# Reordering the head of a one-core recommendation-tower kernel and fusing its selection steps

**Trace summary.** One profiled execution on the slowest core, in us unless ns is written; L12 is line 12 of the kernel. 1 busy time (PEld: TensorE's weight loads), 2 busy tenths in 40 slices (PEclk: granted clock), 3 DMA queues, 4 the chain that ended last, 5 costly groups with the idle time before them and its releaser, 6 DMA issues.

```text
span 1314.0 us, 22890 instructions
## 1 busy us (share of the span) xinstructions
PE 1260.3 (96%) x6027; PEld 1029.3 (78%) x6027; DVE 1160.9 (88%) x3682; ACT 816.3 (62%) x2502; POOL 975.9 (74%) x965
## 2 busy tenths in 40 slices
PE   3699999999999999999999999999999999999998
PEld 3466776788878888788887888878887888878886
DVE  7699999999889988999889998899989998899970
ACT  2567866675566755667556765667556675566543
POOL 7588788878788688877888788886878865465640
PEclk8799999999999999999999999999999999999999
DMA  6451232213221231213322132211312123120201
GB/s 197 117 152 38 56 83 63 54 23 87 57 58 44 45 88 40 59 30 70 70 48 59 24 85 62 56 50 30 91 43 61 37 57 79 39 55 24 36 1 17
DMA packets 107429, 78.30 MB, mean 60 GB/s; under 512 B 52337, under 2 KB 80145, under 8 KB 107221
## 3 DMA queue, kind: packets, MB, share of 16 engines
q1 hardware_dynamic: 95456, 71.18, 21.5%
q0 software_dynamic: 9408, 2.43, 2.1%
q10 hardware_dynamic: 2434, 3.23, 0.9%
HBM read 16.24 MB, written 4.94 MB: 16 GB/s over the span
## 4 chain that ended last, share of the span: by engine, by line
PE 82%; DVE 7%; POOL 4%; issue 2%; ACT 2%; DVEq 0%; POOLq 0%; ACTq 0%
PE u_ps L620 56%; PE x_ps L595 10%; PE post_ps L649 5%; PE post_ps L640 5%; DVE parts L975 4%; PE post_ps L659 2%; POOL parts L366 2%; PE post_ps L667 1%; DVE z_lo L859 1%; POOL xg L478 1%; DVE z_ps L868 1%; PE post_ps L536 1%; ACT parts L831 1%; DVE parts L971 1%; PE u_ps L640 1%
## 5 line engine op out<-in xcount | busy, mean ns | idle before, releaser
L975 DVE SCALAR_TENSOR_TENSOR parts<-u_ps,xp,parts 128x128 f32<-128x128 f32 x2816 | 779.8, 341 | 75.9 <-PE u_ps L620 69.4
L831 ACT ACTIVATE parts<-u_ps,xp 128x128 f32<-128x128 f32 x1920 | 551.9, 372 | 368.2 <-PE u_ps L620 364.6
L366 POOL TENSOR_TENSOR parts<-parts 128x1024 f32<-128x1024 f32 x508 | 621.3, 1223 | 195.5 <-ACT parts L831 107.6
L620 PE MATMUL u_ps<-w_hi,x_hi 128*128 128x512 f32 (+1 forms) x1280 | 557.2, 435 | 5.3 <-DVE parts L975 3.4
L620 PE MATMUL u_ps<-w_hi,x_lo 128*128 128x512 f32 (+1 forms) x1280 | 497.0, 388 | 0.0
L620 PE MATMUL u_ps<-w_lo,x_hi 128*128 128x512 f32 (+1 forms) x1280 | 495.7, 387 | 0.0
L478 POOL DMA_INDIRECT xg<-tbl,ids_all x294 | 282.3, 960 | 91.4 <-issue 61.7
L620 PEld LDWEIGHTS u_ps<-w_hi,x_hi 128*128 128x128 f32 x1280 | 241.8, 189 | 66.3 <-DVE parts L975 22.5
L620 PEld LDWEIGHTS u_ps<-w_hi,x_lo 128*128 128x128 f32 x1280 | 240.3, 188 | 49.2
L620 PEld LDWEIGHTS u_ps<-w_lo,x_hi 128*128 128x128 f32 x1280 | 242.5, 189 | 39.0
L760 ACT ACTIVATE z_hi<-z_ps 117x512 fp32r<-117x512 f32 (+1 forms) x217 | 131.0, 604 | 61.4 <-DVE z_ps L868 56.0
(11 more groups left out here) (106 smaller groups left out, 632.6 us busy)
## 6 DMA issues: line engine op xcount, KB each, us to landing
x_rot<-xt SPq DMA_DIRECT2D x620, 78.0 KB
x2r<-x SPq DMA_DIRECT2D x256, 32.0 KB
xg<-tbl,ids_all POOLq DMA_INDIRECT x294
x_rows<-xp SPq DMA_DIRECT2D x8, 320.0 KB, 4.2
blk<-x_rows SPq DMA_DIRECT2D x128, 20.0 KB
w_twice<-L_rec_f SPq DMA_DIRECT2D x2, 760.5 KB
wt_sb<-W_top SPq DMA_DIRECT2D x1, 768.0 KB, 5.6
w_twice<-L_rec_f SPq DMA_DIRECT2D x2, 370.5 KB
```

The costliest lines, as they stand in the source:

```text
L366: eng.tensor_tensor(s[:, to:to + count], s[:, to:to + count], s[:, of:of + count], ALU.add).then_inc(add_step, 1)
L620: last = pe.matmul(out, x1[:, q % 2, r * P:(r + 1) * P], w[:, cols], start=(k == 0), stop=(k == 2))
L831: act.activation(parts[:, i % 2, features_of(True, i, u) + k, :], u_ps[s % RING][:, k * M:(k + 1) * M], ACT.Copy, scale=xp[:, j % 2, i, f: ...
L975: dve.scalar_tensor_tensor(acc, prod, x0, acc, ALU.mult, ALU.add).then_inc(dve_part, 1)
```

**Starting point.**

| what | value |
|---|---|
| time, median of 3 (lowest to highest) | 1316.27 us (1316.19 to 1317.78) |
| the profiled execution, its own time | 1316.82 us |
| its span | 1314.0 us |
| PE, DVE, ACT, POOL busy | 96%, 88%, 62%, 74% |
| PE busy in the first two of 40 slices, tenths | 3 and 6; 9 from the third slice on |
| first matmul of layer 1 (L620) | 57.80 us |
| issue of the four w0 copies (SP queue, L385) | 9.21 us, for 18.64 us |
| issue of w1 (ACT queue, L723) to landing | 22.9 us |

**Reference program.**

```python
e = jnp.stack([tbl_f[ids[:, f]] for f in range(39)], axis=1)   # 1024 x 39 x 16
xk = x0 = e
for W in (f0, f1, f2):             # (39*39, 128), (128*39, 128), (128*39, 128)
    z = einsum('bfd,bgd->bfgd', x0, xk).reshape(b, f * g, d)
    xk = einsum('bpd,pm->bmd', z, W)
    outs.append(xk)
z = sum(concatenate(outs, axis=1), axis=-1)
h = concatenate([z, dense_ctx], axis=1)
h = maximum(h @ W_top1 + b_top1, 0); h = maximum(h @ W_top2 + b_top2, 0)
y = h @ W_top3
```

**Patch.** Layer 1's weights are issued as ScalarE's first DMA, ahead of its nine small tables instead of behind them. On the SP queue the copies of w0 in DRAM are issued ahead of its nine small tables; the mirrored copy, which was gathered in pieces of one row, becomes a straight copy, and its transposed order is taken when the rows are read to SBUF. VectorE's order changes: the pick of each triple of small tables now stands between the low parts of w1's last six banks, instead of ahead of all ten. In a pick, mask and product become one scalar_tensor_tensor for each feature, and four of the six triples, whose features are evenly spaced, are reduced in one instruction. The one-hot comparisons, 18 before, become two with broadcasts. ScalarE's `v_hi` is moved behind the permutation and the first rotations, and VectorE's `v_lo` behind the first products.

```diff
+TRIPLES = ((2, 16, 30), (10, 13, 38), (21, 22, 23), (31, 33, 35), (5, 17, 29), (3, 14, 24))
...
-        small = sorted((f for f in range(F) if tables[f].shape[0] <= SMALL_ROWS * SMALL_PER), key=lambda f: tables[f].shape[0])
+        small = [f for triple in TRIPLES for f in triple]
...
-        w0_twice = nc.dram_tensor("w0_twice", (2, F, 2 * F, M), FP32).ap()
+
+        w0_cols = nc.dram_tensor("w0_cols", (F, F + ROT - 1, M), FP32).ap()
+        w0_rows = nc.dram_tensor("w0_rows", ((F + ROT - 1) * F, M), FP32).ap()
...
-        PICK_STEPS = 2 + 2 * PICK
+        ONEHOT_STEPS = sum(1 if b - a == c - b else PICK for a, b, c in TRIPLES) + len(row_no) + 1
+        even = [c - b == b - a for a, b, c in TRIPLES]
+        pick_steps = [1 + PICK + (1 if e else PICK) for e in even]
...
             sp.dma_start(ident[:], c_ident).then_inc(ident_in, 16)
+
+            src = w0.rearrange("(f g) m -> f g m", g=F)
+            sp.dma_start(w0_cols[:, 0:F, :], src).then_inc(w0_in, 16)
+            sp.dma_start(w0_cols[:, F:F + ROT - 1, :], src[:, 0:ROT - 1, :]).then_inc(w0_in, 16)
+            for first, n in ((0, F), (F, ROT - 1)):
+                sp.dma_start(w0_rows[F * first:F * (first + n), :].rearrange("(p r) m -> p (r m)", p=F),
+                             w0[0:F * n, :].rearrange("(p r) m -> p (r m)", p=F)).then_inc(w0_in, 16)
             load_small(sp, range(0, n_small, 2))
-
-            for mirrored in range(2):
-                src = w0.rearrange("(g f) m -> f g m" if mirrored else "(f g) m -> f g m", g=F)
-                for first, n in ((0, F), (F, ROT - 1)):
-                    sp.dma_start(w0_twice[mirrored, :, first:first + n, :], src[:, 0:n, :]).then_inc(w0_in, 16)
             sp.wait_ge(w0_in, 16 * 4)
-            for mirrored, dst in ((0, va), (1, vb)):
+            for flat, row, step, dst in ((w0_cols.rearrange("f g m -> (f g) m"), F + ROT, 1, va), (w0_rows, F + 1, F, vb)):
                 for r in range(RPC):
                     n = len(range(r, ROT, RPC))
-
-                    flat = w0_twice[mirrored].rearrange("f g m -> (f g) m")
-                    rows = bass.AP(tensor=flat.tensor, offset=flat.offset + r * M,
-                                   ap=[[(2 * F + 1) * M, F], [RPC * M, n], [1, M]])
+                    rows = bass.AP(tensor=flat.tensor, offset=flat.offset + r * step * M,
+                                   ap=[[row * M, F], [RPC * step * M, n], [1, M]])
                     sp.dma_start(dst[F * r:F * (r + 1), 0:n, :], rows).then_inc(v_in, 16)
...
+            act.dma_start(w1_stage, w1.rearrange("(f g) m -> g f m", g=M)).then_inc(w1_in, 16)
             load_small(act, range(1, n_small, 2))
-            act.dma_start(w1_stage, w1.rearrange("(f g) m -> g f m", g=M)).then_inc(w1_in, 16)
...
-            act.wait_ge(v_prep, CHUNKS + 2)
-            for c in range(CHUNKS):
-                last = act.activation(v_hi[0:rows_of(c), c, :], vs[0:rows_of(c), c, :], ACT.Copy)
-            last.then_inc(v_hi_ready, 1)
             permute(0, 0)
             act.wait_ge(w1_lo_ready, BANKS)
             act.wait_ge(xp_ready, 1)
...
                 rotate_x0(lambda out, x: act.activation(out, x, ACT.Copy), c).then_inc(xr_act, 1)
                 if c == XR_ACT[0]:
                     copy_xt(0)
+            act.wait_ge(v_prep, CHUNKS + 2)
+            for c in range(CHUNKS):
+                last = act.activation(v_hi[0:rows_of(c), c, :], vs[0:rows_of(c), c, :], ACT.Copy)
+            last.then_inc(v_hi_ready, 1)
             copy_xt(1)
...
-            dve.tensor_copy(ids_f, ids_all[:, 0, :]).then_inc(onehot_step, 1)
+            for n, (a, b, c) in enumerate(TRIPLES):
+                if even[n]:
+                    dve.tensor_copy(ids_f[:, PICK * n:PICK * (n + 1)], ids_all[:, 0, a:c + 1:b - a]).then_inc(onehot_step, 1)
+                else:
+                    for k, f in enumerate((a, b, c)):
+                        dve.tensor_copy(ids_f[:, PICK * n + k:PICK * n + k + 1], ids_all[:, 0, f:f + 1]).then_inc(onehot_step, 1)
             dve.wait_ge(counted, 2 * len(row_no) + 1)
-            dve.wait_ge(onehot_step, 1)
-            for i, f in enumerate(small):
-                dve.tensor_scalar(not_before[:, i, :], row_no[per[i]], ids_f[:, f:f + 1], None, ALU.is_le).then_inc(onehot_step, 1)
-            dve.wait_ge(onehot_step, n_small + 1)
+            dve.wait_ge(onehot_step, ONEHOT_STEPS - len(row_no) - 1)
+            for q in row_no:
+                i, n = per.index(q), per.count(q)
+                dve.tensor_tensor(not_before[:, i:i + n, :], row_no[q].unsqueeze(1).broadcast_to([P, n, SMALL_ROWS + 1]),
+                                  ids_f[:, i:i + n].unsqueeze(2).broadcast_to([P, n, SMALL_ROWS + 1]), ALU.is_le).then_inc(onehot_step, 1)
+            dve.wait_ge(onehot_step, ONEHOT_STEPS - 1)
             dve.tensor_tensor(onehot, not_before[:, :, 0:SMALL_ROWS], not_before[:, :, 1:SMALL_ROWS + 1],
                               ALU.subtract).then_inc(onehot_step, 1)
-            for n in range(PICKS):
+
+            def pick_rows(n):
+
                 q, w = per[PICK * n], widths[PICK * n]
                 bank = small_banks[(TURNS + n) % len(small_banks)][:, 0:PICK * w].rearrange("p (i w) -> p i w", w=w)
-                mask = q_mask[:, 0:PICK * q].rearrange("p (i q) -> p i q", q=q)
                 rows = picked_q[:, 0:PICK * q * D].rearrange("p (i q d) -> p i q d", q=q, d=D)
-                done = n * PICK_STEPS
+                done = sum(pick_steps[:n])
                 dve.wait_ge(block_ready, n + 1)
                 reach(dve, pick_step, done)
-                dve.tensor_copy(first_row, bank[:, :, w - 1]).then_inc(pick_step, 1)
+                dve.tensor_tensor(in_block, ids_f[:, PICK * n:PICK * (n + 1)], bank[:, :, w - 1], ALU.subtract).then_inc(pick_step, 1)
                 dve.wait_ge(pick_step, done + 1)
                 for k in range(PICK):
-                    f = small[PICK * n + k]
-                    dve.tensor_scalar(mask[:, k, :], q_no[:, 0:q], first_row[:, k:k + 1], ids_f[:, f:f + 1],
-                                      ALU.add, ALU.is_equal).then_inc(pick_step, 1)
+                    dve.scalar_tensor_tensor(rows[:, k], q_no[:, 0:q].unsqueeze(2).broadcast_to([P, q, D]), in_block[:, k:k + 1],
+                                             bank[:, k, 0:q * D].rearrange("p (q d) -> p q d", d=D),
+                                             ALU.is_equal, ALU.mult).then_inc(pick_step, 1)
                 dve.wait_ge(pick_step, done + 1 + PICK)
-                dve.tensor_tensor(rows, bank[:, :, 0:q * D].rearrange("p i (q d) -> p i q d", d=D),
-                                  mask.unsqueeze(3).broadcast_to([P, PICK, q, D]), ALU.mult).then_inc(pick_step, 1)
-                dve.wait_ge(pick_step, done + 2 + PICK)
-                for k in range(PICK):
-                    f = small[PICK * n + k]
-                    dve.tensor_reduce(xg[:, D * f:D * (f + 1)], rows[:, k].rearrange("p q d -> p d q"), AX.X, ALU.add).then_inc(pick_step, 1)
+                a, b, c = TRIPLES[n]
+                if even[n]:
+                    dve.tensor_reduce(xg[:].rearrange("p (f d) -> p f d", d=D)[:, a:c + 1:b - a, :],
+                                      rows.rearrange("p i q d -> p i d q"), AX.X, ALU.add).then_inc(pick_step, 1)
+                else:
+                    for k, f in enumerate((a, b, c)):
+                        dve.tensor_reduce(xg[:, D * f:D * (f + 1)], rows[:, k].rearrange("p q d -> p d q"),
+                                          AX.X, ALU.add).then_inc(pick_step, 1)
+
             for u in range(BANKS):
                 fs = bank_features(u)
                 cols, n = slice(fs[0] * M, (fs[-1] + 1) * M), len(fs) * M
                 dve.wait_ge(w1_bank_ready, u + 1)
                 dve.tensor_tensor(w1_lo[:, cols], w1_stage[:, cols], u_ps[u % RING][:, 0:n], ALU.subtract).then_inc(w1_lo_ready, 1)
+                if u >= BANKS - PICKS:
+                    pick_rows(u - (BANKS - PICKS))
 
...
-            dve.wait_ge(v_hi_ready, 1)
-            for c in range(CHUNKS):
-                last = dve.tensor_tensor(v_lo[0:rows_of(c), c, :], vs[0:rows_of(c), c, :],
-                                         v_hi[0:rows_of(c), c, :].bitcast(FP32), ALU.subtract)
-            last.then_inc(v_lo_ready, 1)
             dve.wait_ge(w1_lo_ready, BANKS)
             dve.wait_ge(xp_ready, 1)
             for c in XR_DVE[:2]:
...
                 if c < len(XR_DVE) - 2:
                     rotate_x0(dve.tensor_copy, XR_DVE[c + 2]).then_inc(xr_dve, 1)
                 first_product(c)
+            dve.wait_ge(v_hi_ready, 1)
+            for c in range(CHUNKS):
+                last = dve.tensor_tensor(v_lo[0:rows_of(c), c, :], vs[0:rows_of(c), c, :],
+                                         v_hi[0:rows_of(c), c, :].bitcast(FP32), ALU.subtract)
+            last.then_inc(v_lo_ready, 1)
             x1_low(0)
             sum_x1(0)
```

(16 more changed lines are left out.)

**Forecast.** The head was taken as all that can change, its permutation waiting for gathers and last pick. Ready at 38 us instead of 43.9 us, with 0.5 us given back by the fold, it gains 5.5 us: 1310.8 us, between 1306.5 and 1315.5 us.

**Outcome.** The kernel now needs 0.66% more time.

| what | before | after |
|---|---|---|
| time, median (lowest to highest) | 1316.23 us (1315.55 to 1317.78), 6 runs | 1324.90 us (1324.35 to 1326.66), 6 runs |
| ratio of after to before, 95% interval | | 1.0066 [1.0053, 1.0079] |
| span of the profiled execution | 1314.0 us | 1323.8 us |
| first matmul of layer 1 | 57.80 us | 66.84 us |
| PE busy in the first two slices, tenths | 3 and 6 | 2 and 5 |

What follows compares the result with a forecast made beforehand.

Steps and rivals of the forecast that it cites:

- the last pick ends about 20 us after w1 lands: Head, VectorE: four banks take some 5 us, then six times a low part (0.69 us) and a pick (1.8 us).
- 17 us: Head: w1, issued 5 us earlier but sharing the engines with the copies of w0, should land near this time.
- 37 us: Head, VectorE: when the last pick should end, so that the permutation xp is ready at 38 us.
- The danger that was named: Head: large copies and tables crowd w1's pieces, w1 lands at 24 us, permutation waits until 44 us: 1318 us; slower 0.05.
- priced at a loss of 0.5 us: Head: VectorE's fold of layer 0's weights, now beside the permutation, was to give about 0.5 us back.
- only the head changes: Whole kernel: behind the head TensorE is busy nine tenths or more of every slice, so nothing else can change.
- the start of layer 1 alone decides: End of the head: what the head gives up should come off the kernel's end one for one.
- the gain of 5.5 us: Head: permutation ready at 38 us instead of 43.9 us, about 0.5 us given back by the fold; time 1310.8 us.
- 9 us off 1316.3 us: Head: if w1 lands by 13 us, the gathers are the bound and 9 us are gained, 1307.5 us.

**Why the prediction was wrong.**

The main cause of the 8.7 us: with w1 (layer 1's weights) issued as ScalarE's first DMA, the issue of the nine small tables behind it holds ScalarE itself until 24.1 us (22.4 us for nine issues, 4.7 us before), so the one-hot copies, on which all of VectorE's picks of rows from small tables rest, and ScalarE's first split of w1 come at 25.4 and 27.6 us (before, at 11.2 and 28.7 us, and there the picks did not stand behind w1). Two runs show it from both sides. With only w1 put first, in the otherwise unchanged kernel, the time was 1324.7 us, 8.3 us slower. With the whole change, but those nine tables issued on the SP queue, it was 1315.8 us, the same as before within its interval (ratio 0.9995 [0.9985, 1.0004]).

- The forecast was 1310.8 us, faster by 5.5 us. The step that failed was "the last pick ends about 20 us after w1 lands": it took ScalarE to be free when w1 lands. w1 landed near 18.9 us, and the forecast had 17 us, without a working. From ScalarE's first bank to the last pick it was 20.9 us, and the forecast had 20 us. Between the landing and that first bank lay 8.7 us, in which ScalarE was still issuing tables (to 24.1 us), loaded its activation table (1.28 us) and then made up its one-hot copies. The forecast had nothing there. So the last pick ended at 48.5 us instead of 37 us.
- The trace of the kernel before had the sign of it. There the four copies of layer 0's weights stood behind nine tables on the SP queue, and their issue took 18.64 us. SP has no computing that it could hold up; ScalarE has.
- The danger that was named, crowded DMA engines that bring w1 only at 24 us, had the right side but not the right mechanism: w1 came at 18.9 us, and moving the issue of the same bytes took the loss away.
- VectorE's fold of layer 0's weights, put beside ScalarE's permutation of the embeddings, was priced at a loss of 0.5 us. From the end of the permutation to VectorE's first rotation of the embeddings it was 0.56 us before and 3.13 us after, so 2.6 us. The seven sums of the fold took 3.83 us while GpSimd copied the other permutations, both in the changed kernel and with the tables on SP. With all picks ahead of w1's low parts again, where GpSimd's copies were over by then, they took 1.50 us, and with GpSimd's copies held back until the fold was done, 1.49 us.
- That only the head changes was right: layer 1 began 9.04 us later and the time rose by 8.7 us. That the start of layer 1 alone decides was not. With GpSimd's permutations held back behind the fold, layer 1 began 2.67 us earlier than in the changed kernel, and the time was no shorter (1326.3 us, against 1324.9 us): the chain of waits ran through GpSimd's gathers for the second group and its first sum of layer 1's scaled products, which came 2.4 us later (86.9 us, against 84.5 us).
- Even with the tables on SP the gain of 5.5 us isn't there. w1 lands at 18.5 us, not 17 us. The last pick then ends at 39.4 us, not 37 us, and the permutation at 40.5 us, 3.4 us earlier than before; but the slowed fold lets VectorE's first rotation begin only 0.9 us earlier (43.61 us against 44.47 us), and layer 1 as much.
- Two sums of the forecast are off by tenths, which changes nothing: its terms (43.9 less 38 less 0.5) give 5.4 us and not 5.5 us, and 9 us off 1316.3 us are 1307.3 us and not 1307.5 us.

What remains open: what exactly was full when an issue was held, the issuing engine's queue or what stands behind both queues. SP's tables were held too (6.94 us for the longest), behind the copies of layer 0's weights. The new order of those copies and the fused steps were not put into the kernel before by themselves, so what each is worth in the total is not shown.

**What to carry to other kernels.**

An early load is not free on an engine that also computes: put a large DMA last on that engine, or issue what follows it elsewhere, and read the duration of the issue rows (ACTq, SPq) before moving one. When work is put beside an engine that was idle, ask what the neighbours do in that moment, as the fold met GpSimd's copies here. A head hands on several starts; over six kernels here the end of the program followed GpSimd's first sum more closely (within 1.2 us) than TensorE's first matmul of the stream (4.4 us), though only one of the six parts the two.

**What the runs showed of the hardware.**

The issue of one table of 62.5 KB behind w1 on ScalarE took 13.46 us, where the longest of the nine took 0.95 us with the tables ahead of w1. ScalarE ran nothing else in that time.

VectorE and GpSimd slowed each other in some pairs only. Seven sums of two SBUF tiles took 3.83 us instead of 1.50 us beside GpSimd's copies, and three copies of VectorE 2.60 us instead of 1.04 us; GpSimd's three copies took 3.06 us in the first case and 3.43 us in the second, and 2.83 us in the kernel before. The low parts of w1, which read one SBUF tile and one PSUM bank, took 0.69 us in the kernel before, beside GpSimd's copies (33.98 us) and without them (37.10 us). The Trainium skill's page "SBUF — State Buffer", section "Who interferes with whom", says that a VectorE instruction with two SBUF inputs contends with a GpSimd instruction that reads SBUF, that copies can contend, and that one with at most one SBUF input doesn't, outside the modes that use two ports. All three cases agree with it here.
